# The expert stage in eight units of a quarter of the tokens, as one stream of tiles

## The diff under test

The tokens of a loop are handled in four quarters, so there are eight units of 40 slot tiles (320 in place of 288), each of two groups. Every engine walks the 320 tiles as one stream; a table (begin) says at which tile the pass of each of the 24 groups starts: groups 0 to 7 route from x, 8 to 15 gather the first loop's results and route again, 16 to 23 gather the second loop's. Three passes stand ahead of the first tile and six behind the last. A pass is spread over 12 tiles (groups below 8) or 18. The rings have eight places; gathered rows have three buffers, the rows to scatter two, and the copy of them by ScalarE is gone. There are four row buffers of 8 x 16 x 128 rows in DRAM; they are set to zero once, in the setup, in place of the padding that each unit wrote behind its regions. The code of the tile itself is the same.

```diff
@@ -203,11 +203,15 @@
         def _(act):
             for dst, src in w["small"]:
                 act.dma_start(dst, src).then_inc(small_in, 16)
+            act.wait_ge(const, 4)
+            for rows in rows_in:
+                whole = rows.rearrange("(p r) d -> p (r d)", p=P).rearrange("p (r n) -> p r n", n=512)
+                act.dma_start(whole, blank[:, :].unsqueeze(1).to_broadcast([P, whole.shape[1], 512])).then_inc(zeroed, 16)
             act.wait_ge(small_in, 16 * len(w["small"]))
...
             run(pool, step)
 
-def swiglu_int(nc, x, w, center):
+def swiglu_int(nc, x, w, center, zeroed, all_zeroed):
 
 
     CH = HIDDEN // P
@@ -814,6 +818,10 @@
                 step(b // 2, b % 2)
 
         block = ctx.enter_context(nc.Block())
+
+        @block.gpsimd
+        def _(pool):
+            pool.wait_ge(zeroed, all_zeroed)
 
...
-    HB = BATCHES // 2
-    HT = HB * TILES
-    CAP = (HT + 1) * P
+def experts(nc, x, z, w, tri, ins, out, rows_in):
+
+
+    IT = 8
+    GROUPS = BATCHES * TILES // IT
+    PER = 2
+    CHUNKS = GROUPS // PER
+    UNITS = LOOPS * CHUNKS
+    HT = PER * IT
+    CAP = HT * P
     SLOT_TILES = 2 * HT + EXPERTS
-    ITERS = HB // 2
-    IT = HT // ITERS
-    TPI = SLOT_TILES // ITERS
-    UNITS = 2 * LOOPS
-    RING = 6
-    LAG = 4
-    assert TPI % RING == 0 and TPI % 2 == 0
+    N = UNITS * SLOT_TILES
+    SIDES = (LOOPS + 1) * GROUPS
+    RING, HELD, LAG = 8, 6, 4
+    STAGES = 18
+    EARLY = 3
+    begin = {3: 0, 4: 12, 5: 24, 6: 36, 7: 48, 8: 104, 9: 122, 10: 140, 11: 158, 12: 177, 13: 200, 14: 220, 15: 240,
+             16: 300, 17: 310}
+    assert SLOT_TILES % RING == 0
+
+    def sides(n):
+
+        return [(k, s) for k, at in begin.items() for s in range(STAGES)
+                if at + s * (12 if k < GROUPS else 18) // STAGES == n]
+
+    def routes(k):
+
+        return k < LOOPS * GROUPS
+
+    def gathers(k):
+
+        return k >= GROUPS
+
...
-            step(ITERS - 1)
-
-        STAGES = 18
-
-            if ph >= 1 and isinstance(j, int) and j == 0:
-                return [s for s in (2 * (i - 7), 2 * (i - 7) + 1) if 0 <= s < STAGES]
-            return [i] if i < STAGES else []
-
-        TABLE_LINKS = 15
+        side_chain = sem("side_chain")
+
+        def tiles_of(k):
+
+            return IT * (k % GROUPS)
+
+        def run(tile, side):
+
+            for k in range(EARLY):
+                for s in range(STAGES):
+                    side(k, s)
+            for n in range(N + LAG + 1):
+                tile(n)
+                for k, s in sides(n):
+                    side(k, s)
+            for k in range(EARLY + len(begin), SIDES):
+                for s in range(STAGES):
+                    side(k, s)
+
+        def is_tile(v):
+
+            return 0 <= v < N
 
         block = ctx.enter_context(nc.Block())
...
@@ -1055,239 +1059,186 @@
             sp.dma_start(w13[:, :, FF:2 * FF], ins["L1_ffn_w3"].rearrange("e d f -> d e f")).then_inc(w_in, 16)
             for e in range(EXPERTS):
                 sp.dma_start(w2[:, e, :, :], ins["L1_ffn_w2"][e].rearrange("(c f) d -> f c d", f=P)).then_inc(w_in, 16)
-            for u in range(UNITS):
-
-                sp.wait_ge(tables, u + 1)
-                for e in range(EXPERTS):
-                    end = sp.value_load(end_of[0:1, u % 2, e:e + 1], min_val=CAP * e, max_val=CAP * e + HT * P)
-                    sp.dma_start(rows_in[u % 2][bass.ds(end, P), :], nought[:, :]).then_inc(padded, 16)
-                sp.wait_ge(padded, 16 * EXPERTS * (u + 1))
-                sp.wait_ge(scattered, 16 * 2 * HT * (u + 1))
-
-                def step(j):
-                    for i in range(TPI):
-                        n = SLOT_TILES * u + TPI * j + i
-                        row = sp.value_load(row_of[0:1, u % 2, bass.ds(TPI * j + i, 1)],
-                                            min_val=0, max_val=EXPERTS * CAP - P)
-                        if due(n - RING + 1):
-                            sp.wait_ge(x_turned, n - RING + 1)
-                        sp.dma_start(xin[:, i % RING, :], rows_in[u % 2][bass.ds(row, P), :])\
-                          .then_inc(x_loaded[i % RING], 16)
-                run(u, sp, step)
+            for n in range(N):
+                u, v = n // SLOT_TILES, n % SLOT_TILES
+                if v == 0:
+                    sp.wait_ge(tables, u + 1)
+                    for a in range(PER):
+                        sp.wait_ge(scattered[a], 16 * 2 * IT * (u + 1))
+                row = sp.value_load(row_of[0:1, u, v:v + 1], min_val=0, max_val=EXPERTS * CAP - P)
+                if n >= RING:
+                    sp.wait_ge(x_turned, n - RING + 1)
+                sp.dma_start(xin[:, n % RING, :], rows_in[u % CHUNKS][bass.ds(row, P), :]).then_inc(x_loaded[n % RING], 16)
 
         @block.tensor
...
-                def gather(j):
-                    m = ITERS * (ph - 1) + j
-                    pool.wait_ge(gat_ready, m + 1)
-                    if due(m):
-                        pool.wait_ge(gather_go, m)
-                    pool.tensor_tensor(spare[:, 0:1], nought[:, 0:1], nought[:, 0:1], ALU.add).then_inc(gather_go, 1)
-                    for k in range(2):
-                        for t in range(IT):
-                            pool.indirect_dma_start(yg[:, k, t, :], None, rows_out[(ph - 1) % 2],
-                                                    bass.IndirectOffsetOnAxis(ap=gat_idx[:, k, t:t + 1], axis=0))\
-                                .then_inc(gathered, 16)
-
-                def scatter(j):
-                    q = ITERS * (ph + 1) + j
-                    pool.wait_ge(rows_ready, q + 1)
-                    pool.wait_ge(scat_ready, q + 1)
-                    if due(q):
-                        pool.wait_ge(scatter_go, q)
-                    pool.tensor_tensor(spare[:, 1:2], nought[:, 0:1], nought[:, 0:1], ALU.add).then_inc(scatter_go, 1)
-                    for k in range(2):
-                        for t in range(IT):
-                            pool.indirect_dma_start(rows_in[(ph + 1) % 2],
-                                                    bass.IndirectOffsetOnAxis(ap=scat_idx[:, k, t:t + 1], axis=0),
-                                                    rows[:, t, :], None).then_inc(scattered, 16)
-
-                def step(j):
-                    if ph >= 1 and not (isinstance(j, int) and j == ITERS - 1):
-                        gather(j + 1)
-                    if ph + 1 < UNITS:
-                        scatter(j)
-
-                if ph >= 1:
-                    gather(0)
-                run(ph, pool, step)
+
+            def scatter(k):
+                loop, t0, u = k // GROUPS, tiles_of(k), k // PER
+                pool.wait_ge(xn_ready, k + 1)
+                pool.wait_ge(scat_ready, k + 1)
+                for a in range(2):
+                    for t in range(IT):
+                        pool.indirect_dma_start(rows_in[u % CHUNKS],
+                                                bass.IndirectOffsetOnAxis(ap=scat_idx[:, loop, a, t0 + t:t0 + t + 1], axis=0),
+                                                xn[:, k % 2, t, :], None).then_inc(scattered[k % 2], 16)
+
+            def gather(k):
+                loop, t0, u = k // GROUPS - 1, tiles_of(k), (k - GROUPS) // PER
+                pool.wait_ge(tables, u + 1)
+                for s in range(RING):
+                    pool.wait_ge(y_stored[s], 16 * (SLOT_TILES // RING) * (u + 1))
+                if k >= GROUPS + 3:
+                    pool.wait_ge(added, k - GROUPS - 2)
+                for a in range(2):
+                    for t in range(IT):
+                        pool.indirect_dma_start(yg[:, k % 3, a, t, :], None, rows_out[u % CHUNKS],
+                                                bass.IndirectOffsetOnAxis(ap=gat_idx[:, loop, a, t0 + t:t0 + t + 1], axis=0))\
+                            .then_inc(gathered[k % 3], 16)
+
+            for k in range(GROUPS):
+                scatter(k)
+            gather(GROUPS)
+            gather(GROUPS + 1)
+            for k in range(GROUPS, 2 * GROUPS):
+                if k + 2 < 2 * GROUPS:
+                    gather(k + 2)
+                scatter(k)
+            for k in range(2 * GROUPS, 3 * GROUPS):
+                gather(k)
```

More of the change, by code:

```diff
@@ L209, in _ @@
         def _(pool):
-            for m in (w["ident"], w["identb"], w["mask"]):
+            for m in (w["ident"], w["identb"], w["mask"], blank):
                 last = pool.memset(m[:, :], 0.0)
@@ L961, in experts @@
             sb(name, [P, IT], F32) for name in ("mean", "diff", "m2", "var", "rstd", "rtmp", "ms"))
[L962 to L965, removed]
+        yg = sb("yg", [P, 3, 2, IT, DIM], F32)
+        xn = sb("xn", [P, 2, IT, DIM], F32)
         xnT = sb("xnT", [P, IT * P], F32)
@@ L1012, in experts @@
         y_made, y_ready = sem("y_made"), sem("y_ready")
-        gather_go, scatter_go = sem("gather_go"), sem("scatter_go")
```

(193 more changed lines are left out.)

500 lines of the change are left out of this document (118 added, 382 removed).

## The computation

```python
x = x + attention0(layernorm(x))        # 16 heads of 8, all keys
x = x + swiglu_int(layernorm(x))        # hidden 384
x = x + attention1(layernorm(x))        # causal, normalised q and k
x = x + experts(layernorm(x))

def experts(z):                         # 8 experts, F = 256, T = 16 * 512 tokens of D = 128
    for _ in range(2):
        z_norm = rmsnorm(z, norm_w)
        scores = softmax(z_norm @ router_w)
        topk_vals, topk_idx = top_k(scores, 2)
        cw = topk_vals / (sum(topk_vals) + 1e-9)     # spread over the 8 experts
        mixed = 0
        for e in range(8):
            mixed += cw[:, e] * ((silu(z_norm @ w1[e]) * (z_norm @ w3[e])) @ w2[e])
        z = z + mixed
    return z
```

## The kernel as it stood

| what | value |
|---|---|
| median of 3 runs | 3087.8 us (3084.61 to 3100.94) |
| the profiled execution | 3085.21 us, span 3083.5 us |
| busy over the span | TensorE 2162.6 us (70%), VectorE 1936.9 us (63%), ScalarE 1505.2 us (49%), GpSimd 1224.8 us (40%) |
| 256 scatter transfers (GpSimd, L1278) | 248.9 us busy, 972 ns each, 84.9 us idle just before them |
| 256 gather transfers (GpSimd, L1265) | 242.8 us busy, 948 ns each, 81.8 us idle just before them |
| the load of the expert weights begins, with 126 GB/s | about 1,790 us |
| scatter transfers issued from 1,815 to 1,940 us | 66 (four groups of 16, and two more) |
| granted TensorE clock, mean | 0.838 of full speed |
| DMA over the span | 191.38 MB, mean 62 GB/s |

### One profiled run, no edit

The page is one execution under the profiler, slowest core; times in us unless marked ns, Lnnn a source line. Parts: engine busy times, 40 slices in busy tenths (PEclk is TensorE's granted clock), DMA queues, the critical chain, the costliest instruction groups (busy, mean ns, idle before and its releaser), DMA issues. The chain is left out here.

```text
span 3083.5 us, 46692 instructions
## 1 busy us (share of the span) xinstructions
PE 2162.6 (70%) x13376; PEld 945.9 (31%) x13376; DVE 1936.9 (63%) x6441; ACT 1505.2 (49%) x3516; POOL 1224.8 (40%) x1732
## 2 busy tenths in 40 slices
PE   1799999998787588888898831685565556546740
PEld 0222222222254233333333221353343334333420
DVE  6699999999576477777777646455233434343332
ACT  0488888888522276676666620343233323323320
POOL 2334244332000466566566335223444434443234
PEclk9999999999999599898989765788677767777875
DMA  2543344333000324433423211221222212222221
GB/s 71 102 75 64 71 84 80 63 69 63 1 1 1 78 57 75 82 61 68 84 60 67 43 55 35 69 64 61 61 61 63 65 56 68 62 63 77 81 68 53
DMA packets 193673, 191.38 MB, mean 62 GB/s; under 512 B 29456, under 2 KB 179088, under 8 KB 187280
## 3 DMA queue, kind: packets, MB, share of 16 engines
q1 hardware_dynamic: 126240, 131.63, 20.7%
q0 software_dynamic: 16384, 33.59, 3.5%
q10 hardware_dynamic: 50800, 23.16, 2.6%
HBM read 94.44 MB, written 92.27 MB: 61 GB/s over the span
## 5 line engine op out<-in xcount | busy, mean ns | idle before, releaser
L586 ACT ACTIVATE l_PT<-l_ps 128x512 f32<-128x512 f32 (+3 forms) x2048 | 944.3, 519 | 350.4 <-PE l_ps L471 334.8
L661 DVE TENSOR_REDUCE l_nmax<-l_ps 128x1 f32<-128x512 f32 x1024 | 638.7, 682 | 81.2 <-PE l_ps L459 79.9
L459 PE MATMUL l_ps<-KT,QT 48*128 48x512 bf16 (+3 forms) x2048 | 584.6, 364 | 148.0 <-DVE l_nmax L661 55.7
L471 PE MATMUL l_ps<-QT,KT 64*128 64x512 bf16 (+3 forms) x2048 | 624.7, 358 | 4.1 <-ACT l_PT L586 3.6
L657 DVE CUSTOM_DVE_ANT_0 l_thrown<-l_ps,mask 128x128 bf16<-128x128 f32 (+3 forms) x1024 | 456.7, 487 | 186.3 <-PE l_ps L459 175.8
L487 PE MATMUL l_ps<-l_PT,vv 128*32 128x512 f32 (+3 forms) x4096 | 485.6, 549 | 7.1 <-POOL l_PT L779 3.5
L1319 DVE TENSOR_TENSOR moe_h<-moe_ps,moe_sg 128x256 f32<-128x256 f32 x288 | 121.9, 423 | 387.9 <-ACT moe_sg L1181 194.2
L459 PEld LDWEIGHTS l_ps<-KT,QT 48*128 48x128 bf16 x2048 | 142.6, 95 | 721.7 <-DVE l_nmax L661 388.7
L1102 PE MATMUL moe_ps<-moe_w,moe_xinT 128*128 x576 | 350.3, 694 | 0.0
L1175 ACT ACTIVATE moe_xinT<-moe_ps,norm_w 128x128 f32<-128x128 f32 x288 | 105.6, 367 | 378.2 <-PE moe_ps L1097 219.6
L1120 PE MATMUL moe_ps<-moe_w,moe_hT 128*128 x1152 | 206.3, 306 | 116.6 <-issue 58.4
(11 more groups left out here) (236 smaller groups left out, 2933.7 us busy)
## 6 DMA issues: line engine op xcount, KB each, us to landing
l_spread<-l_slots SPq DMA_DIRECT2D x64, 768.0 KB, 7.5
QT<-l_spread SPq DMA_DIRECT2D x64, 384.0 KB, 6.9
KT<-l_spread SPq DMA_DIRECT2D x64, 384.0 KB, 8.9
moe_xin<-rows_in SPq DMA_DIRECT2D x288, 64.0 KB
rows_out<-moe_y ACTq DMA_DIRECT2D x288, 64.0 KB
x<-in_L_attn_x_dram SPq DMA_DIRECT2D x8, 512.0 KB, 7.2
QT<-l_mrows SPq DMA_DIRECT2D x256, 6.0 KB
rows_in<-moe_rows,moe_scat_idx POOLq DMA_INDIRECT x256
```

Of the source, the lines that this page charges most:

```text
L459: mm = pe.matmul(ps[:, ring(S1, u), 0:width(i)], QT[rows, par, pair, i * P:(i + 1) * P], KT[rows, par, pair, 0:width(i)], start=True, stop ...
L471: mm = pe.matmul(ps[:, ring(S2, u), first(i):SEQ], KT[rows, own, pair, i * P:(i + 1) * P], QT[rows, own, pair, first(i):SEQ], start=True, ...
L586: act.activation(PT[:, r % 2, i, j, first(i):SEQ], ps[:, ring(S2, u), first(i):SEQ], ACT.Exp, scale=scale).then_inc(exp_done, 1)
L661: dve.tensor_reduce(to, ps[:, ring(S1, u), 0:width(i)], X_AXIS, ALU.max, negate=True)\
```

## On the chip

The kernel now needs 1.1% more time.

The changed kernel takes 3125.34 us (median of 10 runs, 3120.84 to 3133.62) against 3087.87 us, a ratio of 1.0113 (95% interval 1.0094 to 1.0133): slower by 1.1%, where 2,990 us was forecast.

The account below looks back on a forecast made before the run. The prediction took row transfers, not any engine, to bound the expert stage. Start of tiles 1,880 us, stream 1,006 us (tiles 534, bursts 472), tail 85 and zeroing 20 gave 2,991 us; forecast 2,990 us, range 2,880 to 3,080 us.

Parts of the forecast that it names:

- up to the first tile, zeroing included: Time before the first expert tile: about 1,880 us, plus 20 us for zeroing the row buffers.
- 320 tiles: Tile stream of the expert stage: 320 tiles instead of 288 give 534 us.
- bursts of transfers in the stream: Tile stream: 27 bursts of scatters or gathers fall into it, at 17.5 us each, 472 us.
- tail: After the last tiles: three gathers of 21 us instead of four, last adds and the store, about 85 us.
- The pace of the tiles: Expert stage: undisturbed, 15 tiles start in 25 us, 1.67 us each.
- The size of a burst: Tile stream: 16 transfers cost about 20 us; longer rings let two more tiles, 3 us, pass; 17.5 us taken.
- strongest way to the other side: Longer rings help nothing, bursts cost 21 us each, zeroing delays first attention 40 us: about 3,105 us; chance of slower 0.07.
- row transfers bound the stage: Expert stage, from about 1,790 us to the end: no engine bounds it, row transfers do.
- What a burst does: Expert stage: the copy storing a tile's result waits 168.7 us, for the store of six tiles earlier.
- The stops at unit starts: Expert stage: stops of some 25 us at the starts of units go, since loads now cross units.
- The opening: Before the first tile: waits for three routing groups instead of four and two groups' scatters; 1,940 us becomes about 1,880 us.
- The zeroing: Setup: writing 33.5 MB beside the opening loads and first attention layer adds 20 us.

## Afterwards

### Why the prediction was wrong

The main cause of the measured outcome: while GpSimd issues a run of indirect row transfers, TensorE's semaphore increments reach ScalarE and VectorE microseconds late (a median of 3.03 us in place of 0.04 from a transpose to the copy that waits for it), so the tile stream, the stretch from the first slot tile to the last, all but stands for as long as the run lasts: 71 tiles in 561 us, against 249 in the other 552 us. The change kept every one of these transfers, put more of them into the stream (421 for 384) and joined them into runs of up to 64. It also gave the stream 32 more tiles. The stream grew by 99 us, which took back the 89 us won at the opening and the tail and 10 us more; the zeroing added 22 us. With one transfer of 16 left in, the changed kernel took 2642.2 us; with all of them but a pause of 1.8 us after every fourth, 2848.3 us in place of 3125.3.

The sum of the prediction missed by more than the change moved the time. Its terms beside the traces:

| term | forecast, us | measured, us |
|---|---|---|
| up to the first tile, zeroing included | 1,880 + 20 | 1901.4 |
| 320 tiles | 534 (1.67 each) | 680.1 (2.13 each), in a single run with one transfer of 16 left in |
| bursts of transfers in the stream | 472 (17.5 each) | 433 for the 394 transfers that this run left out (17.6 for 16) |
| tail | 85 | 100.9 |

- **The pace of the tiles, the step that failed.** The prediction took the pace of the fastest 25 us of the trace before, 15 tiles or 1.67 us each, for all 320 tiles, and put the work that stands between them at nothing. Those 25 us lie in the old kernel's last unit, beside which no routing pass runs. With one transfer of 16 left in, the tiles of the changed kernel took 2.13 us each: 146 us more than the term, and more than the 107 us by which the stream missed. Outside the runs of the changed kernel it was 2.22 us. What slows the tiles is in part argued: with one transfer of 16 left in, 2.8 us a tile went by where routing passes stand between the tiles and 1.7 us where none does, but no run left the passes out.
- **The size of a burst came out right by luck.** The prediction took about 20 us of lost time for 16 transfers and took 3 us off for the longer rings, to 17.5 us. Measured were 17.6 us, but the reason was wrong: rings of four in place of eight changed nothing (3125.65 us). What it named as the strongest way to the other side came to 3,105 us, near the measured time, with 21 us a burst; that the rings help nothing came true, the 21 us did not.
- **That row transfers bound the stage**: right for 433 of the stream's 1113 us. The other 680 us are tiles and the passes between them.
- **What a burst does was read wrongly.** The long wait of VectorE's store copy was put down to the store of six tiles earlier, because the copy waits for that too and the profile named no releaser. It was TensorE's signal: in the trace of the kernel before, all 33 such waits of over 1.5 us ended 0.02 us after the record of TensorE's increment, and where the copy waited for a store too, that had landed at least 9.6 us earlier.
- **The stops at unit starts** were said to go, and they went. In the kernel before, 31, 49 and 30 us lie between the last tile of a unit and the first of the next, whose loads wait for the unit's last scatter; with pauses after every fourth transfer these stops stay (34 to 36 us), while the changed layout with the same pauses has no gap over 9.1 us. While that last scatter is issued the old kernel has no loaded tile to run, so part of its runs cost it nothing more; this fits the pauses' smaller gain there (130 us, and 277 us in the changed kernel), but no run tested it apart. With long runs the changed kernel got gaps of its own: three of 22 to 25 us in the run of 64 transfers.
- **The opening**: 79.8 us in place of 140.9, about what was said (60 us less).
- **The zeroing**: 20 us were added; the expert stage began 21.8 us later, and with the zeroing moved into the SwiGLU part the kernel took 3098.4 us, 27.0 us less.
- **The tail**: 85 us were forecast and 100.9 us came, for the last three gathers and the adds.
- **What the layout is worth without long runs**: with a pause after every fourth transfer the old layout takes 2957.7 us and the new one 2848.3 us. The layout is the better one, by 109 us; the runs hid it.

### What to carry to other kernels

Before work is laid beside a run of indirect transfers from GpSimd, look at how many steps of the other engines start per stretch inside and outside such runs: here 1 against 15 in 25 us. Break long runs up, a few transfers at a time with a short pause between (four and 1.8 us here), before changing the order of the work around them. Take the pace of a stream from stretches that hold all of its side work, and not from the fastest: here 2.13 us a tile against 1.67. A long wait whose releaser the profile can't name may be the late signal of an engine that was long done: check which semaphores the waiting instruction has in the code.

### What the runs showed of the hardware

During indirect transfers issued by GpSimd, at 1.25 us each, increments by TensorE arrived late (a median of 3.03 us from a transpose to its copy) while those by ScalarE arrived within 0.09 us (median). A run lets three to five tiles pass, most of them in its first 16 us; late in the run of 64 transfers they start 25 us apart. In fours, with pauses, 16 transfers cost the stream 5.6 us in place of 17.6. Late arrivals lie apart by multiples of 0.70 us in the trace. Of the 63 assertions that the loading queue (SyncE) made in runs, 24 took over 0.5 us; outside, 2 of 253 did. Beyond the first 6 us of a run their median is 0.70 us, and outside 0.02 us. It looks as if something that TensorE, that queue and GpSimd share then serves one item per 0.70 us; what it is stays open. A shorter pause wasn't tried.

The Trainium skill, SBUF — State Buffer, section "Who interferes with whom", says that only the port pair of VectorE and GpSimd contends and that TensorE and ScalarE never wait for anyone. For the ports nothing here contradicts it: VectorE's product took 0.42 us inside and outside the runs. It tells of ports and not of signals, and ScalarE's copy waited 198.0 us in all for TensorE's late signals.

The Trainium skill, DMA: Bandwidth & Descriptors, section "SWDGE vs HWDGE vs iDMA", says that each DMA engine takes turns between the queues fed by GpSimd and those fed by the hardware. The trace agrees as far as it goes: the loads of the tiles, issued by the loading queue, never held up a transpose in the stream after.
